# Decoder layer: the second half's first norm moved from DVE to ACT, with a new order of projections, context values and one POOL power

**Profiler page.** The page is one execution under the profiler, slowest core; times in us unless marked ns, Lnnn a source line. Parts: engine busy times, 40 slices in busy tenths (PEclk is TensorE's granted clock), DMA queues, the critical chain, the costliest instruction groups (busy, mean ns, idle before and its releaser), DMA issues.

```text
span 183.1 us, 4970 instructions
## 1 busy us (share of the span) xinstructions
PE 153.8 (84%) x2055; PEld 99.5 (54%) x2055; DVE 122.8 (67%) x265; ACT 82.3 (45%) x152; POOL 87.1 (48%) x87
## 2 busy tenths in 40 slices
PE   7574726999898399995978989887999999999982
PEld 2142513868566236852766668434665666666661
DVE  4366994795956322999296538799689867666542
ACT  2352351155453242554555852453645455544460
POOL 1258999067493760046433220254555555555530
PEclk9999975999999859999999999999999999999999
DMA  4990199202202320000000000000000002000002
GB/s 140 296 332 0 14 184 101 63 0 51 96 12 74 116 77 11 4 4 0 4 4 0 5 0 4 0 0 0 4 0 0 5 0 59 4 0 0 4 0 57
DMA packets 8982, 7.88 MB, mean 43 GB/s; under 512 B 2560, under 2 KB 7136, under 8 KB 8960
## 3 DMA queue, kind: packets, MB, share of 16 engines
q1 hardware_dynamic: 6480, 5.69, 10.6%
q0 software_dynamic: 2080, 1.35, 5.2%
q10 hardware_dynamic: 400, 0.53, 1.0%
HBM read 8.40 MB, written 0.52 MB: 49 GB/s over the span
## 4 chain that ended last, share of the span: by engine, by line
PE 49%; DVE 25%; issue 8%; POOL 7%; ACT 4%; DMA 3%; POOLq 1%; DVEq 0%; ACTq 0%
PE bank L981 6%; DVE xn_sb L675 6%; PE bank L983 6%; PE bank L982 5%; PE pv L1276 4%; PE bank L1210 4%; DMA x_sb<-x_dram 3%; PE pv L1198 2%; DVE sh L726 2%; PE pv L1280 2%; POOL rstd L322 2%; DVE qG L844 2%; PE pv L1260 2%; PE bank L1042 2%; PE pv L1144 2%
## 5 line engine op out<-in xcount | busy, mean ns | idle before, releaser
L365 POOL TENSOR_TENSOR qG<-qG 128x512 f16<-128x512 f32 (+1 forms) x26 | 30.1, 1157 | 38.6 <-ACT qG L562 38.6
L555 ACT ACTIVATE qG<-bank 128x512 f32<-128x512 f32 (+1 forms) x28 | 16.7, 596 | 28.7 <-PE bank L983 28.7
L844 DVE TENSOR_TENSOR qG<-bank,qG 128x512 f32<-128x512 f32 (+1 forms) x28 | 19.3, 690 | 12.3 <-PE bank L983 12.1
L562 ACT CAST qG<-qG 128x512 f16<-128x512 f32 (+1 forms) x28 | 17.1, 612 | 6.8 <-DVEq L850 4.0
L372 POOL TENSOR_TENSOR ex<-ex,rs 128x512 f32<-128x512 f32 x8 | 8.3, 1042 | 22.0 <-DVE rs L745 21.9
L1276 PEld LDWEIGHTS pv<-wd_sb,qG 128*128 128x128 f16 (+1 forms) x224 | 14.7, 98 | 5.9 <-ACT qG L562 0.8
L1276 PE MATMUL pv<-wd_sb,qG 128*128 128x128 f16 (+1 forms) x224 | 17.1, 219 | 0.6 <-ACT qG L562 0.6
L848 DVE TENSOR_TENSOR qG<-pv,qG 128x512 f32<-128x512 f32 x22 | 15.2, 691 | 0.7
L726 DVE TENSOR_REDUCE sh<-bank 128x8 f32<-128x512 f32 x16 | 9.9, 684 | 5.1 <-PE bank L1061 5.0
L675 DVE TENSOR_SCALAR xn_sb<-x_sb,mv,rstd 128x128 f32<-128x128 f32 x16 | 8.5, 710 | 4.6 <-POOL rstd L322 4.6
L489 ACT COPY ex<-bank 128x512 f32<-128x512 f32 x8 | 4.3, 589 | 15.8 <-PE bank L1071 15.8
(11 more groups left out here) (163 smaller groups left out, 356.8 us busy)
## 6 DMA issues: line engine op xcount, KB each, us to landing
stage<-w_gate_dram SPq DMA_DIRECT2D x3, 256.0 KB, 6.7
stage<-w_up_dram SPq DMA_DIRECT2D x3, 256.0 KB, 2.7
stage<-w_down_dram SPq DMA_DIRECT2D x3, 256.0 KB, 2.9
x_sb<-x_dram SPq DMA_DIRECT2D x2, 256.0 KB, 5.8
out_dram<-x_sb SPq DMA_DIRECT2D x2, 256.0 KB, 2.3
wg_sb<-w_gate_dram POOLq DMA_DIRECT2D x1, 440.0 KB, 5.3
wu_sb<-w_up_dram POOLq DMA_DIRECT2D x1, 440.0 KB, 6.6
wd_sb<-w_down_dram POOLq DMA_DIRECT2D x1, 416.0 KB, 8.0
```

The lines of the kernel that those rows point to most:

```text
L365: nc.gpsimd.tensor_tensor(hs[0:r, u % 2, 1, :], hh[0:r, u % 2, :], hs[0:r, u % 2, 0, :], ALU.subtract).then_inc(h_lo, 1)
L555: nc.scalar.activation(sg[0:r, u % 2, :], gbank(u)[0:r, :], ACT.Silu).then_inc(sg_ready, 1)
L562: nc.scalar.copy(hs[0:r, u % 2, 0, :], hh[0:r, u % 2, :]).then_inc(h_hi, 1)
L844: nc.vector.tensor_tensor(dst, ubank(u)[0:r, :], sg[0:r, u % 2, :], ALU.mult).then_inc(hu_ready, 1)
```

**Timings so far.**

| what | value |
|---|---|
| time, median of 3 runs | 184.96 us (183.81 to 185.44) |
| the profiled execution | 184.96 us, span 183.1 us |
| PE busy | 153.8 us (84%) |
| DVE busy | 122.8 us (67%) |
| ACT busy | 82.3 us (45%) |
| POOL busy | 87.1 us (48%) |
| chain that ended last | PE 49%, DVE 25%, issue 8%, POOL 7%, ACT 4% |
| mean granted TensorE clock | 0.96 of full speed |

**Reference program.**

```python
def norm(x): return (x - mean(x)) / sqrt(var(x) + 1e-5)         # over the 128 features, no gain, no bias

# x: (16, 64, 128): 16 sequences of 64 tokens, 1024 tokens in all. context: (16, 64, 96)
# 1. self-attention, 16 heads of 8
h = norm(x)
q, k, v = h @ Wq.T + bq, h @ Wk.T + bk, h @ Wv.T + bv
q, k = rope(q) / sqrt(8), rope(k)
x = x + (softmax(q @ k.T) @ v) @ Wo.T + bo
# 2. cross-attention, 8 heads of 64
h = norm(x)
q, k, v = h @ Xq, context @ Xk, context @ Xv
x = x + (softmax(q @ k.T / 8) @ v) @ Xo + xbo
# 3. feed-forward: 8 routed experts, top 2 by softmax of the gate, and 2 shared, hidden size 176
h = norm(x)
f = lambda e: (silu(h @ wg[e]) * (h @ wu[e])) @ wd[e]
out = x + f(shared 0) + f(shared 1) + sum over the top 2 of weight[e] * f(e)
```

**Patch.** The normalising of the second half's first norm leaves DVE. DVE now computes only -mean * rstd (`offset`, 128x4), and ACT makes four activations, rstd * x + offset, before it copies the first quad's transposed maxima; ACT also copies the transposed result (`copy_xnT(1, 1)`) at that place, and DVE takes its rest straight after the first quad's maxima. On PE, `queries_keys(1)` comes before `first_scores(0)`, `transpose_xn(1, 1)` straight after it, and `queries_keys(2)` moves from behind `attend(0)` to before `context_values(0)`. On POOL, the power of the first half's middle norm (`inverse_std(2)`) comes after chunk 5 and not after chunk 7. `context_values(5)` and `(6)` move forward in PE's list, as do their copies on ACT, `cross_project(1)` comes before `cross_attend(4)`, and ACT and DVE exchange the copies of the second half's cross queries. The banks of MISC are dealt out anew to suit.

```diff
--- before.py
+++ after.py
@@ -52,12 +52,12 @@
 ORDER = list(range(RT, KT)) + list(range(RT)) + list(range(RT)) + list(range(RT, KT))
 
 
-MISC = ([("ln1_0", 5), ("kx_2", 6), ("kx_3", 7), ("k_0", 6), ("q_0", 7), ("k_1", 6), ("q_1", 7), ("v_0", 5),
-         ("ln1_1", 5), ("cv_0", 6), ("k_2", 7), ("q_2", 6), ("cv_1", 5), ("v_1", 5), ("k_3", 6), ("q_3", 7), ("cv_2", 5),
+MISC = ([("ln1_0", 5), ("kx_2", 6), ("kx_3", 7), ("k_0", 6), ("q_0", 7), ("k_1", 5), ("q_1", 6), ("ln1_1", 7),
+         ("v_0", 7), ("k_2", 5), ("q_2", 6), ("cv_0", 7), ("cv_1", 5), ("v_1", 7), ("k_3", 6), ("q_3", 7), ("cv_2", 5),
          ("wo_0", 5), ("cv_3", 6), ("kx_4", 6), ("ln2_0", 7), ("xq_0_0", 5), ("xq_0_1", 6), ("xq_0_2", 7),
-         ("xq_0_3", 5), ("kx_5", 6), ("wo_1", 7), ("kx_6", 6), ("cv_4", 7), ("kx_7", 6), ("ln2_1", 7)]
-        + [(f"xq_1_{i}", 6 + i % 2) for i in range(HP)]
-        + [("xwo_0", 6), ("cv_5", 7), ("xwo_1", 6), ("xwo_2", 7), ("xwo_3", 6), ("cv_6", 7), ("cv_7", 6), ("xwo_4", 7),
+         ("xq_0_3", 5), ("kx_5", 6), ("wo_1", 7), ("kx_6", 6), ("cv_4", 7), ("kx_7", 6), ("ln2_1", 7), ("cv_5", 6)]
+        + [(f"xq_1_{i}", 7 - i % 2) for i in range(HP)]
+        + [("xwo_0", 7), ("cv_6", 6), ("xwo_1", 7), ("xwo_2", 6), ("xwo_3", 7), ("cv_7", 6), ("xwo_4", 7),
            ("ln3_0", 6), ("xwo_5", 7), ("gate_0", 6), ("xwo_6", 7), ("xwo_7", 6), ("wt_0", 7), ("ln3_1", 6),
            ("gate_1", 7), ("wt_1", 6)])
 MISC_AT = {name: (bank - 5, sum(b == bank for _, b in MISC[:at])) for at, (name, bank) in enumerate(MISC)}
@@ -144,6 +144,7 @@
         mv = sb("mv", [P, 2, TPH, 2])
         ve = sb("ve", [P, 2, TPH])
         rstd = sb("rstd", [P, 2, TPH])
+        offset = sb("offset", [P, TPH])
         minus_half = sb("minus_half", [P, TPH])
         lg = sb("lg", [P, TPH, E])
         lm = sb("lm", [P, TPH])
@@ -199,6 +200,7 @@
         xn_ready = sem("xn_ready")
         var_ready = sem("var_ready")
         rstd_ready = sem("rstd_ready")
+        offset_ready = sem("offset_ready")
         xnT_hi = sem("xnT_hi")
         k_rotated, q_rotated = sem("k_rotated"), sem("q_rotated")
         k_masked, q_masked = sem("k_masked"), sem("q_masked")
@@ -416,9 +418,11 @@
                 split_chunk(c)
             mask_k(3)
             mask_q(3)
-            for c in range(4, 8):
+            for c in range(4, 6):
                 split_chunk(c)
             inverse_std(2)
+            split_chunk(6)
+            split_chunk(7)
             pool.wait_ge(xn_ready, 3)
             x2_bias(0)
             split_chunk(8)
@@ -462,6 +466,14 @@
                 ps, _ = misc_read(act, f"ln{stage}_{hf}")
                 nc.scalar.copy(xnT[:, 0, hf * HALF:(hf + 1) * HALF], ps[:, :]).then_inc(xnT_hi, 1)
 
+            def normalise_second():
+
+                act.wait_ge(offset_ready, 1)
+                for n in range(TPH):
+                    ins = nc.scalar.activation(xn_sb[:, 1, n, :], x_sb[:, TPH + n, :], ACT.Identity,
+                                               bias=offset[:, n:n + 1], scale=rstd[:, 1, n:n + 1])
+                ins.then_inc(xn_ready, 1)
+
             def copy_v(hf):
 
                 if hf == 0:
@@ -528,7 +540,7 @@
                 ins.then_inc(ot_ready, 1)
 
             def copy_xq(hf):
-                for hp in range(2, HP):
+                for hp in ((2, 3), (0, 1))[hf]:
                     ps, free = misc_read(act, f"xq_{hf}_{hp}")
                     nc.scalar.copy(qx[:, hp, hf * HALF:(hf + 1) * HALF], ps[:, :]).then_inc(free, 1)
 
@@ -573,7 +585,10 @@
             copy_kx(3)
             split_weights(xwq_sb[:, 0], xwq_raw, "xq")
             mask_k0()
+            normalise_second()
             for quad in range(4):
+                if quad == 0:
+                    copy_xnT(1, 1)
                 copy_mT(quad)
                 if quad == 0:
                     copy_v(0)
@@ -587,7 +602,6 @@
                 for g in range(G):
                     exponentials(4 * quad + g)
                 if quad == 0:
-                    copy_xnT(1, 1)
                     copy_cv(0)
                 if quad == 1:
                     copy_v(1)
@@ -606,6 +620,7 @@
             copy_kx(7)
             copy_xnT(2, 1)
             cross_exponentials(3)
+            copy_cv(5)
             copy_t(1)
             copy_xq(1)
             copy_otx(1)
@@ -615,15 +630,14 @@
             cross_exponentials(4)
             copy_otx(3)
             cross_exponentials(5)
+            copy_cv(6)
             copy_t(4)
             cross_exponentials(6)
-            copy_cv(5)
             copy_otx(4)
             cross_exponentials(7)
             copy_t(5)
             copy_otx(5)
             nc.scalar.activation(spare[:], attn_b_sb[:, 0:1], ACT.Silu)
-            copy_cv(6)
             copy_t(6)
             copy_cv(7)
             copy_otx(6)
@@ -684,7 +698,7 @@
                 nc.vector.tensor_tensor(xnT[:, 1, tok], ps[:, :], xnT[:, 0, tok], ALU.subtract).then_inc(free, 1)
 
             def copy_xq(hf):
-                for hp in range(2):
+                for hp in ((0, 1), (2, 3))[hf]:
                     ps, free = misc_read(dve, f"xq_{hf}_{hp}")
                     nc.vector.tensor_copy(qx[:, hp, hf * HALF:(hf + 1) * HALF], ps[:, :]).then_inc(free, 1)
 
@@ -873,13 +887,15 @@
             rest_xnT(0)
             dve.wait_ge(ld["cst"], 16)
             rotate(0)
+            dve.wait_ge(rstd_ready, 2)
+            nc.vector.scalar_tensor_tensor(offset[:], mv[:, 1, :, 0], -1.0, rstd[:, 1, :],
+                                           ALU.mult, ALU.mult).then_inc(offset_ready, 1)
             for quad in range(4):
                 for g in range(G):
                     maxima(4 * quad + g)
                 if quad == 0:
+                    rest_xnT(1)
                     rotate(1)
-                    normalise(1, x_sb)
-                    rest_xnT(1)
                 if quad == 1:
                     divide_o(0)
                     rotate(2)
@@ -1293,16 +1309,16 @@
             context_keys(2)
             context_keys(3)
             queries_keys(0)
+            queries_keys(1)
             first_scores(0)
-            queries_keys(1)
+            transpose_xn(1, 1)
             transpose_max(0)
             values(0)
             shifted_scores(0)
-            transpose_xn(1, 1)
+            queries_keys(2)
             context_values(0)
             first_scores(1)
             attend(0)
-            queries_keys(2)
             transpose_max(1)
             context_values(1)
             turn_o(0)
@@ -1337,6 +1353,7 @@
             cross_attend(0)
             context_keys(7)
             transpose_xn(2, 1)
+            context_values(5)
             transpose_p(1)
             cross_queries(1)
             cross_attend(1)
@@ -1347,15 +1364,14 @@
             cross_project(0)
             cross_attend(3)
             cross_scores(3)
+            context_values(6)
             transpose_p(4)
-            context_values(5)
+            cross_project(1)
             cross_attend(4)
-            cross_project(1)
             transpose_p(5)
             cross_project(2)
             cross_attend(5)
             cross_project(3)
-            context_values(6)
             transpose_p(6)
             context_values(7)
             cross_attend(6)
```

**After the run.** The kernel now needs 5.9% less time.

| | before | after |
|---|---|---|
| time, median of 12 runs each | 184.41 us (182.83 to 185.89) | 178.19 us (173.15 to 181.06) |
| profiled execution | 184.96 us, span 183.1 us | 180.81 us, span 179.0 us |
| mean granted TensorE clock, profiled execution | 0.96 | 0.94 |
| PE / DVE busy | 153.8 / 122.8 us | 160.9 / 117.6 us |

The change is faster. The ratio to the kernel before is 0.941, 95% interval 0.935 to 0.947; it is taken over the changed kernel's executions at its highest clock, three of the twelve (173.15, 173.37 and 173.62 us, mean granted clock 0.985), while the other nine took 177.22 to 181.06 us at 0.939 to 0.965, and the medians of all runs alone give 178.19 / 184.41 = 0.966.

The account below looks back on a forecast made before the run. PE's fixed order was taken as the bound: it waits for two norms, then runs at the lower clock. Gains 6.0 + 2.8 + 3.3 + 2.0 = 14.1 us, less 0.6, gave 171.5 us, likely 168.5 to 176.5.

Parts of the forecast that it names:

- the first norm: Second half's first norm, on ACT: PE's 4.9 us wait and 1.5 us for half clock go; gain 6.0 us.
- the middle norm's wait: First half's middle norm: with the power done before DVE ends the maxima, PE's 2.8 us wait goes.
- the half clock behind it: Behind the middle norm: 7 us at clock 0.53 would run at full clock, 3.3 us more.
- the cross-attention: Context values move into PE's waits; 1.6 us waiting for their copies goes, about 2.0 us with the matmuls.
- all new waits: Allowance of 0.6 us taken off the gain for new short waits on ACT and DVE.
- Its condition: The 3.3 us behind the middle norm counted only if the clock then holds.
- its way to be slower: POOL's memsets delay the offset, ACT's maxima copies slide, half clock from 18 us to cross-attention: about 187 us; slower 0.02.
- DVE's 5.19 us: First norm's four DVE operations from 23.67 us, stretched by POOL's work; on ACT estimated 1.3 us from about 16.6.

**Why the prediction was right, and in which steps it was wrong.**

The forecast was 171.5 us, within 168.5 to 176.5, as a sum of four terms: 6.0 us for the first norm, 2.8 for the middle norm's wait, 3.3 for the half clock behind it, 2.0 for the cross-attention. The direction was right, and the changed kernel took 173.2 to 173.6 us in its three executions with a mean granted clock of 0.985, inside the range. In its median, 178.19 us against 184.41 before, it lies outside. Even at the highest clock the gain was 11 us and not 13.5, and two misses offset each other in part: the first norm brought 2 us instead of 6.0 and the cross-attention 3.5 instead of 2.0. That the time still came into the range is partly luck.

**The main cause** of the gain is the middle norm (the one ahead of the cross-attention) of the first half, which no longer stops PE: from the transposed maxima of quad 4 (the last of the four groups of sequences in self-attention) to the first cross scores the kernel took 15.34 us before and 9.13 after, 6.2 us less, made of PE's wait of 2.8 us and of 6.8 us at a clock of about one half behind it, with PE busy, that ran at full clock afterwards. The forecast had 2.8 + 3.3 = 6.1. With only POOL's power of the variance sooner and the cross-attention's new order, and the first norm left as it was, the kernel took 177.37 us, and the stretch 9.67 us. The second cause is the cross-attention, 3.5 us (3.6 in one trace), in every trace that has the new order.

**The middle norm's mechanism was a race, not a fixed wait.** In the kernel before, POOL's power stood behind the splitting of two chunks of expert weights that had to land first. With the power put back there, the changed kernel took 173.36 us once, with no wait for it at all, and 178.99, 182.76 and 182.93 us in three other runs, of which there is no trace. With it put back and the second half's values in bank 5 as well, DVE waited 2.21 us for rstd and PE 2.04, and the kernel took 176.46 us instead of 172.56; in the traces 2.0 us of this are the wait, and 1.8 are a longer stretch at half clock ahead of it. No half clock followed that wait, so the 3.3 us for the clock that the forecast tied to the wait are not always part of it. With the power ahead of the chunks, no trace has PE wait more than 0.4 us for this norm.

**The first norm, forecast at 6.0 us, failed as a step.** It is right as far as the second quad: its transposed maxima came at 30.20 us instead of 36.31, 6.1 us sooner, in the trace of the 173.36 us execution, at full clock there. But 2.6 of these 6.1 us were gone by the third quad, whose first scores came at 39.19 instead of 42.66, and 1.5 more by the fourth quad's maxima, behind 3.4 us at half clock. The forecast left the new numbers of the PSUM banks, which a fixed list hands around, out of its account: the second half's values went to bank 7, where the projection of the last quad's queries goes next, and ACT frees it only behind four exponentials. PE stood 1.9 us, where the sum had 0.6 for all new waits. With one number in the list changed, values in bank 5, that wait went, and the kernel with all parts of the change took 172.56 us, against 177.37 with the first norm left as it was: 4.8 us for the first norm.

**The sum also had no term for half clock at a new place.** Its condition, that the clock holds behind the middle norm, was met in the profiled execution: the clock was 1.00 at 63 to 70 us. New stretches at half clock stood only in its way to be slower, at 187 us; they came in part, and the profiled execution took 180.81. There PE stopped for 1.9 us until 40.15 us, the granted clock fell to one half (1.2 GHz) at 41.3, and stayed there until 58.4 with PE busy throughout: 17 us, which at half speed are 8.5 us by estimate, 17 x 0.50. With the values in bank 5 the way from the second quad's transposed maxima to the fourth's took 21.7 instead of 30.9 us, 9.2 less, of which 1.9 are the wait: the stretch cost about 7.4 us, more than the first norm brings. In the median the kernel took 172.56 us, 5.6 less than the change, for a wait of 1.9. Over all kernels run with the early first norm, those with the values in bank 7 had a mean granted clock of 0.957 or less in 15 of 24 executions; those with bank 5 in none of 8 (0.964 to 1.000). All four traces with the wait have half clock behind it, for 17.1, 17.1, 10.2 and 3.4 us, and the two without it have none between 28 us and the middle norm. In three of the four it falls 0.8 to 1.2 us after the wait ends, in the one with 3.4 us only 5.1 us after, behind another wait of 0.6 us. That removing the wait removes the long stretch is thus shown; why its length differs so much, and why a busy PE doesn't end it sooner, stays open. The Trainium skill, page "TensorE: Matmul & The Clock Gate", section "Part 1: The HAM clock gate", states that idling throttles the array's clock to 1.2 GHz and activity releases it again, at a moment that varies from run to run. That the clock falls behind idle time, and that the release varies, agrees with the traces (3.4 to 17.1 us behind the same wait); but PE was busy for all of the 17 us at half clock, so there its being busy alone did not bring the release.

**The cross-attention, forecast at 2.0 us, was undersized.** The wait for the copies of the context values fell from 1.6 to 0.8 us and did not go, as the forecast had it. But POOL's divisions, for which PE waited 2.6 us before, were covered too, as the context values now stand in that wait, and a wait of 0.7 us for DVE's copy of a cross query went. The stretch from the first cross scores to the last projections took 38.67 us before and 35.15 after; with this part alone put back as before it took 38.66.

**The engine of the first norm mattered less than its place.** The forecast laid DVE's 5.19 us to POOL's work beside it. That is borne out: the longest of the four operations took 3.9 us there, as long as the two POOL operations beside it together (1.93 and 1.92), against a median of 0.34 for that line. With the norm on DVE, but early, the four took 2.88 us, one of them 2.09 beside a memset of POOL, and the kernel took 0.9 us more than the change at the same clock. On ACT they took 1.65 us, where the forecast had 1.3. The Trainium skill, page "SBUF — State Buffer", section "SBUF: two separate sides", states that POOL and those DVE operations that run in a two-port mode share a port pair as an exclusive lock, held for a whole instruction, and that ACT never waits for these. The traces agree: it was single operations that stood, for about as long as POOL's ran (2.09 us beside 2.02), and ACT's four, beside the same memset in the changed kernel, took 0.41 us each.

So the 11.6 us between the span of 183.1 us before and the 171.5 us of the 173.36 us execution (the power late, otherwise the change) are 2.0 from everything up to the fourth quad's maxima (57.38 to 55.42), 6.2 from the middle norm and 3.5 from the cross-attention. The first norm, at 6.0 us the largest single term of the sum, gave least as the change stood, and 4.8 us once the bank was changed.

**What to carry to other kernels.**

When an order of work is changed, follow every shared buffer to its next claimant: who frees it, and what stands before the freeing in that engine's list. A wait of 1.9 us created in this way cost 5.6 us here in the median, through TensorE's clock, and not the same in every execution, so look at the granted clock of each execution before a median is believed. And an engine's small result that others need (here a 128x4 power) belongs ahead of work that waits for transfers, even where one trace shows no wait for it: here the margin in that trace was 0.1 us.

**What the runs showed of the hardware that was not expected.**

The granted clock stood at 0.50 for 17 us with PE busy (41.3 to 58.4 us), after an idle time of only 1.9 us, while longer idle times, 2.6 us at 14 us in the kernel before, passed without a fall in its trace. The kernel with only the power sooner and the cross-attention's new order has the same instructions up to 21 us as the kernel before; its trace has half clock from 17 to 20.5 us and that of the kernel before none there. One kernel thus had executions of 173.15 and 181.06 us, at mean clocks of 0.985 and 0.939, on one core with nothing else changed. And a POOL memset can hold back a DVE operation: a tensor_scalar of 0.34 us took 2.09 us beside one, whereas an addition just before it in the same trace took its usual 0.42 us beside another memset.
